# A routed expert layer: every token through every expert, or tokens sorted by expert through memory

## The chip, the cores and the metric

One core of one Trainium2 chip runs the whole program. The metric is the device time of one execution in microseconds (us); three executions were timed. PE is TensorE, DVE VectorE, ACT ScalarE, POOL GpSimd, SP SyncE.

## The reference, cut to what matters

Two layers over x of shape (4, 512, 128): 4 batches of 512 tokens with 128 channels. Each layer adds an attention-like part and a feed-forward part to x. Layer 0's feed-forward part is a routed mixture of 64 experts and two shared halves:

```python
xn = _layernorm(x)
x = x + _L0_attn_ref(xn, ...) + _L0_ffn_ref(xn, ...)
# _L0_ffn_ref: T = 2048 tokens, H = 128, I = 88, E = 64, TOP_K = 8
rw = _route(x, gate_w, gate_bias)        # (T, 64), 8 non-zero weights in a row
expert_out = vmap(lambda g, u, d: silu(x @ g.T) * (x @ u.T) @ d.T)(Wg, Wu, Wd)
routed = einsum('eth,te->th', expert_out, rw)
shared = silu(x @ Sg.T) * (x @ Su.T) @ Sd.T        # inner width 176
# layer 1: windowed attention (64 keys in the window, the nearest 32 chosen,
# 8 heads) and a dense feed-forward part with ternary weights
```

Only 8 of 64 experts have a weight for a token. The route picks 4 of 8 groups of experts, then 8 experts.

## The kernel before

**Experts.** The inner columns of all experts and of the shared part are laid side by side and cut into NF = 46 blocks of 128 columns a batch, 184 expert steps in all. A step takes all 512 tokens of the batch. `high` (L1367, ScalarE) rounds the step's gate and up weights to fp32r (`Whi`), `split` (L1660, GpSimd) makes the rest (`Wlo`). `experts` (L534, TensorE) runs three fp32r matmuls of 512 columns for the gate (`bank_G`) and three for the up projection (`bank_U`): high by high, high by low, low by high. `silus` (L1379, ScalarE), `products` (L882, VectorE) and, where a block belongs to routed experts, a multiplication with the routing weights (`weights` L890 on VectorE, `tiles` L1670 on GpSimd) make a product tile `S`. `downs` (L549) multiplies it in fp32 with `WdT` and adds all 46 results of a batch in `bank_A`. `spread` (L587, L1431) makes the routing weight of each row from `RW` by a matmul with a selector. Both PSUM banks of gate and up are doubled, and `S` has five tiles. The weights (9 MB) are loaded once and stay in SBUF.

**Other work.** `route` (L563, L955, L1401, L1679) is layer norm, gate, group choice and top 8 of a batch. `attend` is layer 0's attention. When a batch's experts are done, `sums` (L1392) copies `bank_A` to `mo`, and `head` (L712, L1176, L1510) adds it to x and starts layer 1: layer norm, queries, distances. `choose` (L1258, VectorE) finds the 32 nearest of 79 keys in 8 groups of 4 tiles: four rounds of MAX8 and MATCH_REPLACE8. `weights` of GpSimd (L1750), `turns` and `gather` apply them; `dense_up` and `dense_down` are layer 1's feed-forward part.

**Order.** Each engine has one queue. The order of its work is a string in `ORDER`; each letter takes the next piece of one part (`weave`, L144). In "pe", e is half an expert step and m a down matmul; in "dve", e is a product, k a round of `choose`, y a piece of `route`. Waits are on counting semaphores, and an engine waits in order: a piece that waits holds up all that stands behind it.

```python
for k in ORDER[engine]:
    next(parts[k], None)
```

Of the kernel before, what the change touches and what calls it, by code (L numbers as in the profile page):

```python
# [5 lines left out]
F = mybir.dt.float32  # L6
FR = mybir.dt.float32r
# [8 lines left out]
NF = 46  # L16
NR = 44
# [3 lines left out]
TQ = 16  # L21
# [13 lines left out]
BLOCK = 11  # L35
LAG = 3
RING = 5
WRING = 3
CHUNKS = [2, 4, 8, 16, 16]

ORDER = {
    "sp":
        "sssssss",
    "pe":
        "yeyeyeeemeeaeaemaayeeaseeeseeameesmaeesemmmemmeeeemeemumaeeaeeaumeeeueaueemyeeymmmymeeeeemmeeemmeeee"
        "mmeeeemeeemeeeemyemesmeeseememeemsmeemeeeemeemeeeemmsemeeeememeemeeeemyemeymmeemeeeehymeeeemmmemeeme"
        "mheeheeeehmeehhmmeeymeemhmhmeeheeeakeekadeademdeeemeaemmdeadeematmeeteadmeedememmtedteeeemeetmmeeete"
        "mtmmeteemmeetemmmeeeemteaeeetmmtameaeeeteetememameemmseeeeesmeeseeetseeemhtmytmeeetymmtemhteheyeeemm"
        "emeheemememhheeemyehemhmheaeeaeeeemkdekedaedeemeadeammdaedateeeteemmmmedemmeetmmeeetdeeeemmeateamema"
        "eeemmteeteaeeemmesmtestmesemteeeetmestmmeeeememeeeemmeeeetemeamthmmteeeeeamtheatmaehtaeeeteatemmamee"  # L50
        "meheemhheeeemeemmhehmehaekeekmeedeadeedmememamdeamdeeetfemtdefeemmdeemmfeteetdemeeeeeemteememeetmete"
        "mmetmeetmeeeetmmeeetemtmeeetmeemetmmeeeeeemmtmmthvtvvtfhthfthvhvhfhhhvkddkxdfvfvddtvfvtddtvfdtfvfvfv"
        "vfttvttvtxfttfvttvtvxttxtttttt",
    "dve":
        "yyycyyyyyyyyyyeycyyyyyyeayyyayyyyyyeecyyyyeeyamyeemamaemeemaaeuuaumeuemeuuauuuuemeaemeyeymeeyyyyyyym"
        "eeyyyyyymeeyyymeyeyymeemeyyyyemeeyymeemeemeemeemeemeeeemeeyymeehhyyyymheyyeyyyhhmeeymyeyyhyeyyyyymeh"
        "hehhmeyehmehehahmeahemekkkemkkkkakekekakkmekkekkmgekeamagekmaeekkgkmkegekkemekekmkagekkgemekkekkgkmk"
        "keeakmeekmkgeayeyyekemeeygymeehghhmehhgyyyemgyyyyyeyyyyyyyhemeyeyyymyeyhhhemhehyhaemeehmeahehmekkkkk"
# [93 lines left out]
def full(bank):  # L152
    return f"{bank}_filled"


def empty(bank):
    return f"{bank}_emptied"


def uses():  # L160

    table, count = {}, {}

    def add(bank, *key):
        table[key] = (bank, count.get(bank, 0))
# [19 lines left out]
    for k in range(4):  # L185
        add("X0", "sp", 0, k)
# [1680 lines left out]
```

## Time and profile before

| what | value |
|---|---|
| median of 3 executions | 679.23 us (678.14 to 679.41) |
| span of the profiled execution | 676.3 us |
| PE, DVE, ACT, POOL busy | 638.7, 545.1, 444.6, 365.4 us |
| DMA | 15.81 MB, almost all in the first 50 us |
| granted TensorE clock, mean | 0.996 |

The profile is one execution; its span runs from the first to the last instruction. The time of that execution itself is not given apart from the span; the median of the timed ones is 2.9 us above it. Busy is the time in which an engine had an instruction in work. An fp32 matmul stands as two records in the trace, an fp32r one as one. The ends of matmuls are modelled, so the starts of following ones tell the pace better than durations.

### The profile page before, as it was taken

The numbers are of one execution on the slowest core, as the hardware profiler recorded it, in microseconds if no ns is written. First come the engines' busy times: TensorE is split into PE (matmuls) and PEld (weight loads), VectorE is DVE, ScalarE is ACT, GpSimd is POOL, SyncE is SP. The second block draws the span as 40 slices with busy tenths as digits, with TensorE's granted clock in tenths as the row PEclk, the third lists the DMA queues.
The fourth block names the chain that finished last, engine by engine and source line by source line (L and its number), as shares of the span: only waits on it lengthen the run. The fifth ranks groups of instructions, "written<-read, shape, count | busy, mean of one in ns | idle before, by whom it ended". The sixth has DMA issues, their size and how long they took to land.

```text
span 676.3 us, 14256 instructions
## 1 busy us (share of the span) xinstructions
PE 638.7 (94%) x4792; PEld 430.7 (64%) x4792; DVE 545.1 (81%) x2461; ACT 444.6 (66%) x802; POOL 365.4 (54%) x448
## 2 busy tenths in 40 slices
PE   4887999999999999999999999999999999998886
PEld 3544766667656666767567567666567776675675
DVE  5987778645975999997976899965485999967997
ACT  3674454646787957448587786455888956467953
POOL 2278366566462787665452886653763576621220
PEclk9999999999999999999999999999999999999999
DMA  8940000000000000000000000000000000000000
GB/s 297 392 131 1 0 1 0 1 0 1 0 1 1 2 2 1 1 1 1 2 0 2 2 1 2 1 1 1 1 1 1 2 1 1 1 1 17 18 18 17
DMA packets 12968, 15.81 MB, mean 23 GB/s; under 512 B 1728, under 2 KB 10832, under 8 KB 12384
## 3 DMA queue, kind: packets, MB, share of 16 engines
q1 hardware_dynamic: 12896, 14.91, 6.3%
q8 instruction: 38, 0.62, 0.4%
q14 instruction: 34, 0.28, 0.1%
HBM read 13.85 MB, written 1.05 MB: 22 GB/s over the span
## 4 chain that ended last, share of the span: by engine, by line
PE 61%; DVE 24%; ACT 7%; POOL 4%; issue 3%; DMA 0%; DVEq 0%; POOLq 0%; ACTq 0%
PE bank_A L522 17%; PE bank_U L522 14%; PE bank_G L522 14%; PE bank_X L522 14%; DVE Wk L1278 6%; DVE m L1275 5%; DVE S L859 4%; DVE GWk L859 2%; POOL PR L1654 2%; ACT L1350 1%; PE bank_X L531 1%; ACT Ed L1345 1%; PE bank_X L825 1%; ACT PR L1345 1%; ACT L1345 1%
## 5 line engine op out<-in xcount | busy, mean ns | idle before, releaser
L1654 POOL TENSOR_TENSOR Wlo<-Wgu,Whi 128x256 fp32r<-128x256 f32 x184 | 134.9, 743 | 119.5 <-ACT Whi L1345 116.5
L522 PE MATMUL bank_A<-S,WdT 128*128 128x512 f32 x346 | 172.2, 599 | 0.2 <-POOL S L1654 0.2
L1654 POOL TENSOR_TENSOR S<-S,Rb 128x512 f32<-128x512 f32 x84 | 108.6, 1294 | 72.0 <-DVE S L859 71.4
L859 DVE TENSOR_TENSOR S<-S,bank_U 128x512 f32<-128x512 f32 x173 | 116.6, 684 | 37.5 <-PE bank_U L522 23.3
L1345 ACT ACTIVATE Whi<-Wgu 128x256 fp32r<-128x256 f32 x184 | 73.0, 413 | 53.0 <-PE bank_U L522 48.5
L522 PE MATMUL bank_G<-xH,Whi 128*128 128x512 f32 x184 | 94.7, 515 | 8.0 <-POOL Wlo L1654 3.8
L522 PE MATMUL bank_U<-xH,Whi 128*128 128x512 f32 x184 | 93.4, 508 | 1.6 <-DVE wT L859 1.1
L522 PEld LDWEIGHTS bank_A<-S,WdT 128*128 128x128 f32 x346 | 61.7, 189 | 34.6 <-issue 21.4
L1278 DVE MATCH_REPLACE8 Wk<-m,Wk 128x79 f32<-128x79 f32 x384 | 82.2, 226 | 0.0
L1345 ACT ACTIVATE bank_G<-bank_G 128x512 f32<-128x512 f32 x83 | 48.4, 583 | 42.9 <-PE bank_G L522 42.6
L1345 ACT ACTIVATE S<-bank_G 128x512 f32<-128x512 f32 x90 | 53.7, 596 | 34.3 <-PE bank_G L522 27.5
L859 DVE TENSOR_TENSOR S<-Rb,bank_G 128x512 f32<-128x512 f32 x83 | 56.4, 680 | 22.5 <-ACT bank_G L1345 17.6
L522 PE MATMUL bank_U<-xH,Wlo 128*128 128x512 f32 x184 | 72.9, 396 | 0.0
L522 PE MATMUL bank_G<-xH,Wlo 128*128 128x512 f32 x184 | 72.9, 396 | 0.0
L522 PE MATMUL bank_G<-xL,Whi 128*128 128x512 f32 x184 | 72.8, 396 | 0.0
L522 PE MATMUL bank_U<-xL,Whi 128*128 128x512 f32 x184 | 72.7, 395 | 0.0
L1275 DVE MAX8 m<-Wk 128x8 f32<-128x79 f32 x384 | 63.9, 228 | 0.0
L522 PEld LDWEIGHTS bank_G<-xH,Whi 128*128 128x128 f32 x184 | 34.7, 189 | 34.7 <-issue 17.2
L522 PEld LDWEIGHTS bank_U<-xH,Whi 128*128 128x128 f32 x184 | 34.7, 189 | 23.8 <-issue 8.9
L1345 ACT ACT_TABLE_LOAD x38 | 48.8, 1283 | 0.7
L1350 ACT ACT_TABLE_LOAD x35 | 44.9, 1283 | 6.5 <-DVE mv L926 4.4
L1654 POOL TENSOR_TENSOR Wk<-Ed,Wk 128x316 f32<-128x316 f32 x31 | 26.8, 863 | 37.1 <-DVE Wk L1278 36.9
(294 smaller groups left out, 1176.0 us busy)
## 6 DMA issues: line engine op xcount, KB each, us to landing
Wgu<-in_Wgu SPq DMA_DIRECT2D x2, 2048.0 KB, 14.4
xs<-in_x SPq DMA_DIRECT2D x4, 256.0 KB, 6.0
wqk<-in_w_qkv SPq DMA_DIRECT2D x1, 1024.0 KB, 6.9
Wgu<-in_Wgu SPq DMA_DIRECT2D x1, 1024.0 KB, 9.5
out<-xs SPq DMA_DIRECT2D x3, 256.0 KB, 2.3
Wgu<-in_Wgu SPq DMA_DIRECT2D x1, 512.0 KB, 4.7
wout<-in_w_out SPq DMA_DIRECT2D x1, 512.0 KB, 8.1
wvT<-in_wvT SPq DMA_DIRECT2D x1, 512.0 KB, 9.2
```

The costliest lines, as they stand in the source:

```text
L522: return engine.matmul(dst, lhsT, rhs, start=start, stop=stop)
L531: p = engine.transpose(t[0:rows, 128 * i:128 * i + 128], src3[:, i, :], ident)
L825: p = engine.transpose(t[:, 128 * i:128 * i + 128], Wm[s][:, i, :], ident)
L859: return engine.tensor_tensor(dst, a, b, op)
L1275: top[i] = own(engine.max(w8[:, i, 8 * r:8 * r + 8], v[:, i, :]))
L1278: p = engine.match_replace(wk[:, i, :], w8[:, i, 8 * r:8 * r + 8], v[:, i, :], TAKEN)
L1345: return engine.activation(dst, src, f, bias=bias, scale=scale, accum_out=acc)
L1350: engine.preload_act_table_set(LNEXP)
L1654: return engine.tensor_tensor(dst, a, b, op)
```

## The change

A batch's tokens are sorted by expert through device memory, and each expert works on its own tokens only, in fp32.

- Every expert has 64 fixed places (SLOT) in a buffer `XS` of 8192 rows; tokens beyond 64 go to extra tiles of 64 places, as many as 63. `XS` and `YS` exist twice.
- `route` on VectorE ranks each token among those of its expert with small matmuls (`rank`), and works out 8 row numbers (`rows`) and 8 weights (`wsel`) for each token. `rows` is an index tile for GpSimd.
- `sends` on GpSimd scatters the normed rows: 32 indirect transfers a batch, each of 128 rows of 512 bytes. `XS` is cleared once at the start (4 MB each).
- An expert step now takes 512 places, that is 8 tiles of one expert each. A batch has 2 shared steps, 8 steps over the fixed places and 8 over extra tiles: STEPS = 18, 72 in all, whatever the routing. A step loads 256 KB of `XS` (`slots_in`, SyncE), transposes it (`slot_turns`), multiplies each 64 tokens as the stationary operand with 176 gate and up columns of their expert, makes silu times up, transposes the result (`hidden_turns`), multiplies with the down weights (128 columns a tile), copies it out (`results`) and stores it to `YS` (`slots_out`).
- The weights of 60 experts stay in SBUF. Those of the other 4 and of the extra tiles are streamed by SyncE into a ring of 16 (`weights`): 68 tiles of 152 KB a batch. For an extra tile the expert's number is read into registers by SyncE.
- `gets` on GpSimd gathers the results, 32 indirect transfers a batch, into 8 landing tiles, and `joins` on VectorE adds each with its weight to x. A batch's gathers wait until all its 16 steps are stored; its layer 1 waits until all 32 are joined.
- `bank_G0`, `G1`, `U0`, `U1` and `A` now hold gate and up halves, transposes and results, each one deep. The fp32r splits, `spread`, `RW`, `Rb`, the weight products and `sums` are gone. ORDER is new in all queues, with 407 pieces on SP where there were 7.

```diff
-NF = 46
-NR = 44
+SHARED = 2
+QUADS = 16
+STEPS = SHARED + QUADS
+SLOT = 64
+GUD = 2 * NI + C
+ROWS = 2 * NE * SLOT
+RES = 60
+RING = 16
+LAND = 8
 ...
+            def slots_in():
+                for m in range(B * QUADS):
+                    n = step_of(m)
+                    b = n // STEPS
+                    yield
+                    sp.wait_ge(*scattered(b))
+                    if m >= 2:
+                        sp.wait_ge(full(bank("xt", step_of(m - 2))), nth("xt", step_of(m - 2)) + 1)
+                    load(loaded(m)[0], xq[m % 2][:, :, :],
+                         XS[b % 2][slots_of(n):slots_of(n) + 512, :].rearrange("(j p) c -> p j c", p=128))
 ...
+                    if k >= RING:
+                        sp.wait_ge("down", owner[k - RING][0] + 1)
+                    if spill(n):
+                        if t % 4 == 0:
+                            sp.wait_ge(empty(bank("rank", b)), nth("rank", b) + 1)
+                            _, at = nc.values_load_multi_w_load_instructions(
+                                erow[0:1, b, e:e + 4], engines=[engine.engine], min_val=0, max_val=(NE - 1) * C,
                                skip_runtime_bounds_check_because="a count of at most 63 experts, times 128")
+                        src = d["WE"][bass.ds(at[t % 4], C), :]
 ...
             def experts():
                 for n in range(total):
-                        mm(t[:, :], Whi[w][:, at:at + 128], xH[:, :], True, False)
-                        mm(t[:, :], Whi[w][:, at:at + 128], xL[:, :], False, False)
-                        mm(t[:, :], Wlo[w][:, at:at + 128], xH[:, :], False, True).then_inc(
+                            for i in range(2):
+                                for h in range(2):
+                                    at, w = 128 * (2 * k + i) + SLOT * h, 2 * (2 * k + i) + h
+                                    weight_here(pe, n, w)
+                                    p = mm(t[SLOT * h:SLOT * (h + 1), 2 * NI * i:2 * NI * (i + 1)],
+                                           xqT[routed(n) % 2][:, at:at + SLOT], weight(n, w)[:, 0:2 * NI])
 ...
             def downs():
+                        for w in range(8):
+                            i, h = w // 2, w % 2
+                            p = mm(t[SLOT * h:SLOT * (h + 1), 128 * i:128 * i + 128], hT[:, SLOT * w:SLOT * (w + 1)],
+                                   weight(n, w)[0:NI, 2 * NI:])
 ...
             def products():
+                        dve.wait_ge("silu", 2 * n + k + 1)
+                        if n:
+                            dve.wait_ge(full(bank("ht", n - 1)), nth("ht", n - 1) + 1)
+                        emptied(tt(hs[:, 2 * k:2 * k + 2, :], sg[:, 2 * k:2 * k + 2, :], u, ALU.mult), key, n)
+            def joins():
+                        dve.wait_ge(f"got{n % LAND}", 16 * (n // LAND + 1))
+                        stt(x, land[:, n % LAND, :], wsel[:, b, i, k:k + 1], x, ALU.mult, ALU.add).then_inc(
 ...
             def route(b):
+                t = filled("rank", b)
+                a = own(ts(rk[:, 0:1], t[0:NE, 320:321], 1.0, 1.0 / SLOT, ALU.max, ALU.mult))
 ...
+                ts(rows[:, b, :], pick8[:, :, :].rearrange("p i k -> p (i k)"), -1.0 / KEY, 1.0 / KEY, ALU.mult,
+                   ALU.add).then_inc(sems("rows"), 1)
+                    for k in range(8):
+                        last[i] = own(stt((ta, tb)[i % 2][:, 64 * k:64 * k + 64], sfc[:, at], pick8[:, i, k:k + 1], sc[:, at],
+                                          ALU.is_equal, ALU.mult, acc=wsel[:, b, i, k:k + 1]))
 ...
-            def split(n):
-                tt(Wlo[w][:, :], Wgu[:, n % NF, :], Whi[w][:, :].bitcast(F), ALU.subtract).then_inc(sems("wlo"), 1)
+            def sends():
+                            po.wait_ge("rows", b + 1)
+                            po.wait_ge(f"cleared{r}", 16)
+                            engine.indirect_dma_start(
+                                out=XS[r], out_offset=bass.IndirectOffsetOnAxis(ap=rows[:, b, at:at + 1], axis=0),
+                                in_=xns[r][:, i, :], in_offset=None).then_inc(sems(scattered(b)[0]), 16)
+            def gets():
+                        for k in range(2):
+                            po.wait_ge(*stored(k, b))
+                        if n >= LAND:
+                            po.wait_ge("joined_y", n - LAND + 1)
+                        engine.indirect_dma_start(
+                            out=land[:, n % LAND, :], out_offset=None, in_=YS[b % 2],
+                            in_offset=bass.IndirectOffsetOnAxis(ap=rows[:, b, at:at + 1], axis=0)).then_inc(
+                            sems(f"got{n % LAND}"), 16)
```

The new order, by letters. On POOL, i is a scatter, m a gather, q a piece of layer 1; it begins "cyaiiiiiaaiiyaiiiaiaiiaiiaiii". From batch 0's first gather on it takes turns: 32 gathers, 32 scatters of batch 2, gathers of batch 1, scatters of batch 3, gathers of batch 2 and, after the last step, of batch 3. On DVE, the first joins of batches 0 to 3 stand behind the products of steps 20, 38, 56 and 72, the last of batches 0 to 2 behind those of steps 30, 50 and 67. Of `choose`, the 80 pieces of batches 0 and 1 stand ahead of the last product; the joins of batch 3 stand among the 40 pieces of batch 2. On PE, 17 of 44 pieces of `attend`, the routes of batches 0 and 1 and batch 0's shared steps stand ahead of the first sorted step; all of `dense_down` and most of batch 2's layer 1 stand behind the last. On ACT, the order switches the activation table 50 times, before 74 times.

## Rows read from the trace of the kernel before

**Rows 1.** The page: busy time by engine, and the chain that ended last
```profile
PE 638.7 (94%) x4792; PEld 430.7 (64%) x4792; DVE 545.1 (81%) x2461; ACT 444.6 (66%) x802; POOL 365.4 (54%) x448
...
PE 61%; DVE 24%; ACT 7%; POOL 4%; issue 3%; DMA 0%; DVEq 0%; POOLq 0%; ACTq 0%
PE bank_A L522 17%; PE bank_U L522 14%; PE bank_G L522 14%; PE bank_X L522 14%; DVE Wk L1278 6%; DVE m L1275 5%; DVE S L859 4%; DVE GWk L859 2%; POOL PR L1654 2%; ACT L1350 1%; PE bank_X L531 1%; ACT Ed L1345 1%; PE bank_X L825 1%; ACT PR L
```

**Rows 2.** Windows: width, busy time by engine, clock, DMA share, GB/s
```profile
0.00:40.00 40.00, 26.93 (x107) 18.07 (x108) 30.03 (x108) 22.64 (x38) 13.65 (x23) 1.00 0.91 325
...
100.00:600.00 500.00, 494.26 (x3521) 326.27 (x3520) 408.74 (x1819) 338.49 (x603) 300.05 (x367) 1.00 0.01 1
600.00:677.00 77.00, 62.25 (x894) 49.62 (x892) 61.10 (x449) 52.46 (x106) 14.24 (x18) 0.96 0.05 16
```

**Rows 3.** Timeline of TensorE, one expert step, then two short stretches: start, duration, count
```profile
133.15 1.02 PE L522 MATMUL bank_A<-S,WdT 128*128 128x512 f32 x2
133.61 0.79 PE L522 MATMUL bank_G<-xH,Whi 128*128 128x512 f32 x1
134.24 0.39 PE L522 MATMUL bank_G<-xL,Whi 128*128 128x512 f32 x1
...
135.40 1.02 PE L522 MATMUL bank_A<-S,WdT 128*128 128x512 f32 x2
...
227.38 1.08 PE L522 MATMUL bank_X<-PR,cst 128*64 128x512 f32 x4
...
282.50 1.95 PE L522 MATMUL bank_X<-PR,wvT 128*128 128x128 f32 x16
284.20 0.48 PE L522 MATMUL bank_G<-xH,Whi 128*128 128x512 f32 x1
```

**Rows 4.** Groups by form on ScalarE
```profile
L1345 ACT ACTIVATE Whi<-Wgu 128x256 fp32r<-128x256 f32 x184 | 73.0, 413 | 53.0 <-PE bank_U L522 48.5 <-DMA WdT<-in_WdT 1.3
L1345 ACT ACTIVATE S<-bank_G 128x512 f32<-128x512 f32 x90 | 53.7, 596 | 34.3 <-PE bank_G L522 27.5 <-PE bank_A L522 6.4
L1345 ACT ACT_TABLE_LOAD x38 | 48.8, 1283 | 0.7
L1345 ACT ACTIVATE bank_G<-bank_G 128x512 f32<-128x512 f32 x83 | 48.4, 583 | 42.9 <-PE bank_G L522 42.6
```

**Rows 5.** Groups by form on VectorE: busy, mean ns of one
```profile
L859 DVE TENSOR_TENSOR S<-S,bank_U 128x512 f32<-128x512 f32 x173 | 116.6, 684 | 37.5 <-PE bank_U L522 23.3 <-ACT S L1345 12.1
L1278 DVE MATCH_REPLACE8 Wk<-m,Wk 128x79 f32<-128x79 f32 x384 | 82.2, 226 | 0.0
L1275 DVE MAX8 m<-Wk 128x8 f32<-128x79 f32 x384 | 63.9, 228 | 0.0
L859 DVE TENSOR_TENSOR S<-Rb,bank_G 128x512 f32<-128x512 f32 x83 | 56.4, 680 | 22.5 <-ACT bank_G L1345 17.6 <-PE bank_A L522 4.8
...
L1278 DVE MATCH_REPLACE8 Wk<-m,Ed 128x79 f32<-128x79 f32 x128 | 27.4, 226 | 0.0
L1275 DVE MAX8 m<-Ed 128x8 f32<-128x79 f32 x128 | 21.1, 226 | 8.1 <-ACT Ed L1345 8.1
...
L859 DVE TENSOR_TENSOR xs<-xs,bank_X 128x128 f32<-128x128 f32 x12 | 3.4, 280 | 0.5 <-PE bank_X L522 0.3
```

**Rows 6.** Groups by form on GpSimd
```profile
L1654 POOL TENSOR_TENSOR Wlo<-Wgu,Whi 128x256 fp32r<-128x256 f32 x184 | 134.9, 743 | 119.5 <-ACT Whi L1345 116.5 <-DVE hg L867 2.6
L1654 POOL TENSOR_TENSOR S<-S,Rb 128x512 f32<-128x512 f32 x84 | 108.6, 1294 | 72.0 <-DVE S L859 71.4
L1654 POOL TENSOR_TENSOR Wk<-Ed,Wk 128x316 f32<-128x316 f32 x31 | 26.8, 863 | 37.1 <-DVE Wk L1278 36.9
L1654 POOL TENSOR_TENSOR Wm<-Wk,sm 128x316 f32<-128x316 f32 x31 | 22.1, 714 | 8.0 <-PE bank_U L825 3.4 <-issue 1.4 <-PE bank_X L825 0.6
L1654 POOL TENSOR_TENSOR z<-z,rq 128x512 f32<-128x512 f32 x12 | 12.7, 1060 | 2.6 <-DVE rq L1115 1.1 <-DVE rq L1119 1.0 <-DVE z L859 0.4
L1654 POOL TENSOR_TENSOR PR<-GWk,wqk 128x256 f32<-128x256 f32 x16 | 11.3, 738 | 13.1 <-PE bank_X L522 13.1
```

**Rows 7.** Timeline of the SyncE queue: issues, start and duration
```profile
0.73 0.43 SPq L450 DMA_DIRECT2D xs<-in_x  x1
...
39.61 0.42 SPq L450 DMA_DIRECT2D dec<-in_dec  x1
```

**Rows 8.** The page: DMA issues, KB each, us to landing; queue q1
```profile
q1 hardware_dynamic: 12896, 14.91, 6.3%
...
out<-xs SPq DMA_DIRECT2D x3, 256.0 KB, 2.3
...
out<-xs SPq DMA_DIRECT2D x4, 64.0 KB, 1.5
```

**Rows 9.** Timeline of VectorE: end of the first routing, and one operation twice
```profile
6.80 1.12 DVE L864 TENSOR_SCALAR xn<-xs,mv,lnv 128x128 f32<-128x128 f32 x4
...
27.34 0.18 DVE L1072 RECIPROCAL rsum<-rsum 128x4 f32<-128x4 f32 x1
...
39.59 2.38 DVE L864 TENSOR_SCALAR xn<-xs,mv,lnv 128x128 f32<-128x128 f32 x4
```

**Rows 10.** Timeline of ScalarE and VectorE: the last batch after its experts
```profile
596.65 0.60 ACT L1345 ACTIVATE mo<-bank_A 128x512 f32<-128x512 f32 x1 [2.46 <-PE bank_A L522]
...
620.36 0.67 DVE L1275 MAX8 m<-Ed 128x8 f32<-128x79 f32 x4 [2.59 <-ACT Ed L1345]
```

More of the change, by code:

```diff
@@ L157, in empty, with shared, routed, step_of @@
     return f"{bank}_emptied"
+def shared(n):
+    return n % STEPS < SHARED
+def routed(n):
+    return n // STEPS * QUADS + n % STEPS - SHARED
+def step_of(m):
+    return m // QUADS * STEPS + SHARED + m % QUADS
+def spill(n):
+    return routed(n) % 2 == 1
+def quad(n):
+    return routed(n) % QUADS // 2
+def slots_of(n):
+    return (ROWS // 2 if spill(n) else 0) + 8 * SLOT * quad(n)
+def streamed():
+    table = {}
+    for m in range(B * QUADS):
+        n = step_of(m)
+        for t in range(8):
+            if spill(n) or 8 * quad(n) + t >= RES:
+                table[n, t] = len(table)
+    return table
 def uses():
@@ L701, in routes @@
                     yield from route(b)
-            def spreads():
-                for b in range(B):
-                    for k in range(4):
-                        yield from spread(b, k)
             def attends():
@@ new lines, in route @@
+                dve.wait_ge("ej", b + 1)
+                a = own(stt(sfc[:, :], ta[:, 0:256], -KEY, place, ALU.mult, ALU.add))
+                dve.wait_ge(*a)
+                for i in range(NT):
+                    a = own(engine.max(pick8[:, i, :], sfc[:, NE * i:NE * i + NE]))
+                dve.wait_ge(*a)
+                ts(rows[:, b, :], pick8[:, :, :].rearrange("p i k -> p (i k)"), -1.0 / KEY, 1.0 / KEY, ALU.mult,
+                   ALU.add).then_inc(sems("rows"), 1)
+                yield
@@ new lines, in silus @@
+            def silus():
+                for n in range(total):
+                    for k, key in enumerate("gu"):
+                        yield
+                        t = filled(key, n)
+                        if n:
+                            sc_.wait_ge(empty(bank(key, n - 1)), nth(key, n - 1) + 1)
+                        v = t[:, 0:4 * NI].rearrange("p (j w) -> p j w", j=2)[:, :, 0:NI]
+                        act(sg[:, 2 * k:2 * k + 2, :], v, ACT.Silu).then_inc(sems("silu"), 1)
+                    if n == total - 1:
+                        logarithms()
@@ L1635, in ends @@
                     emptied(act(x[:, i, :], t[:, 0:128], ACT.Copy), "dec", B - 1, i)
-            def spreads(b):
-                for k in range(4):
-                    yield from spread(b, k)
             def every(part):
@@ L1760, in weights @@
                     po.wait_ge("zeroed", 2)
+                    for r in range(2):
+                        po.wait_ge(f"cleared{r}", 16)
                     if g >= 2:
```

716 lines of the change are left out of this document (377 added, 339 removed).

## Prediction

> **What bounds the kernel now.** I read the page's busy times and chain first. TensorE is busy 638.7 of 676.3 us and holds 61% of the chain that ended last; VectorE is next with 545.1 us and 24% [rows 1]. The windows place this: from 100 to 600 us TensorE works 494 of 500 us, so nothing else sets that stretch. Only the last 77 us differ: there VectorE holds the end [rows 2]. The timeline then prices a step. From one down matmul at 133.15 us to the next at 135.40 us are 2.25 us: six fp32r matmuls 0.23 us apart and one fp32 matmul of about 0.86 us [rows 3]. 184 steps make 414 us, two thirds of TensorE's work. The change replaces just this work, and hands a part of it to GpSimd, SyncE and the DMA engines, which have almost nothing to do after 50 us.
>
> **TensorE.** Eight fp32 matmuls of 128 columns took 1.95 us, 0.244 each [rows 3]. A sorted step has two groups of four transposes, 2 x 0.98 = 1.96 us. Its eight gate and up matmuls have 176 columns and only 64 stationary columns. The row for that form is the pair of 512 columns into the two column halves: 1.08 us for both, where one full-width matmul takes 0.86 [rows 3]. So the halves overlap. Scaled by columns a pair costs 0.37 us, four pairs 1.5; down, with 128 columns, four pairs cost 1.1. A sorted step is thus 4.55 us, 64 of them 291 us; a shared step (1.2 + 0.98 + 0.98) 3.1 us, eight 25 us. That is 316 against 414 us. `spread` and the transposes of `mo` and of the weights go too, about 14 us. TensorE falls to about 526 us. [...]
>
> **VectorE.** Away go 116.6 + 56.4 us of products and weightings [rows 5] and about 22 us of the early ones and of small operations. New are 144 products of 176 columns at 0.33 us (between 0.28 for 128 and 0.68 for 512 columns, [rows 5]), 48 us; 128 joins at 0.29, 37 us; 4 shared adds, 3 us; and about 14 us more routing a batch, 56 us (32 small masked sums of 0.25 us and some ten operations on 256 columns). 545 - 195 + 144 = 494 us.
>
> **ScalarE.** Away go 73.0 + 53.7 + 48.4 us [rows 4] and some 16 of small copies; 24 table loads of 1.283 us fewer are 31 us. New are 200 copies of 512 columns at 0.6 and 144 silus at 0.33, 167 us. 445 - 222 + 167 = 390 us. Neither engine becomes the bound on average.
>
> **SyncE and the DMA engines.** An issue on SyncE takes 0.43 us, 0.47 with its gap [rows 7]. 272 streamed weights and 128 places in and out are 188 us. 68 fetches of four registers have no row: at least nothing, at most a landing of 2.3 us each [rows 8], 156 us. I take half, 266 us in all, under the 413 us in which they lie. Bytes: 51.7 MB of weights, 33.6 in and out, 16.8 scattered and gathered, 8.4 cleared, 7 others, 117.5 MB. At the 325 GB/s of the first 40 us [rows 2] that is 362 us. By packets (12896 took 6.3% of 16 x 676.3 us, 53 ns each, [rows 8]) some 160,000 would take 530 us; the new ones are mostly 512 bytes, smaller than the mean of 1156, so this is an upper end. Both lie under the total, but the cover is thin in the sorted stretch.
>
> **GpSimd.** It loses 134.9 + 108.6 us [rows 6] and keeps about 115. It gains 256 indirect transfers. What one costs the engine is the disputed number; no row shows an indirect transfer or any DMA from GpSimd. From below: an issue on SyncE, 0.43 us [rows 7]. From above: the engine is held for a whole landing, 1.5 us for 64 KB and 2.3 for 256 KB [rows 8]. I take 1.3 us, nearest to the 64 KB row, less something for the flight that it need not attend. Per batch 64 of them and 16 us of other work (q pieces, (26.8 + 22.1)/4 = 12.2, [rows 6]) are 99 us. A batch of TensorE's window is 413/4 = 103 us. So GpSimd just keeps up, and above 1.36 us it does not.
>
> [...]
>
> **The sum, along the path.** (1) Batch 0's routing ends at 27.5 us now [rows 9]. About 4 us of products and fp32r preparation go from ahead of it; marks, ranks, three crossings between engines and the row numbers add about 8: 31 us. Clearing `XS` (4.2 MB behind 3 MB) is done by then at 325 GB/s. (2) 32 scatters, 42 us, with `attend`'s 10 us between them in the same queue, then a landing and a load of places, 4 us: the first sorted step starts at 87 us. Before, the first expert step needed no routing. (3) TensorE's other work is 639 - 414 - 14 = 211 us. About 30 lie ahead of 87 us and 82 behind the last step (the last window's 62 [rows 2], and 20 of batch 2's layer 1), so 99 us fall in the window, with 291 + 19 us of steps: 409 us at 98.9% busy as from 100 to 600 us [rows 2], 413 us. The last step ends at 500 us. (4) Behind it lie batch 3's gathers and batch 2's `choose`. `choose` costs (82.2 + 63.9 + 27.4 + 21.1)/4 = 49 us a batch [rows 5], with 32 joins and the context products 62 us; GpSimd needs 3 + 42 + 13 = 58 us beside it. 62 us. (5) Batch 3's layer 1, from `mo` at 596.65 us to the end at 676.3 [rows 10], less 2.3 us for `mo` itself: 77 us. Sum 87 + 413 + 62 + 77 = 639 us, set against the span of 676.3; with the 2.9 us between that span and the median, **642 us, said as 640**. So 98 us of TensorE's steps are saved, and some 50 are given back in waiting at the two ends.
>
> **Rivals.**
> *A. GpSimd sets the pace; slower.* Each 0.1 us above 1.36 us costs 3.2 us at the start, 16 us over the 160 transfers of gathers 0 to 2 and scatters 2 and 3, which stand in one queue and turn about, and 3.2 at the end: about 22 us. It decides from 1.53 us a transfer (640 + 39). At 1.9 us the time is near 760. For it: turns in one in-order queue, each batch waiting for all 32. Against: an issue costs SyncE only 0.43 us.
> *B. The halves do not overlap in this form.* Then gate and up cost 8 x 0.30 = 2.4 us and down 1.95: 1.8 us a step, 64 x 1.8/0.989 = 116 us more, 755 us. Against it stands the overlapping pair [rows 3].
> *C. One bank each stalls the steps.* A step's banks pass PE, ACT, DVE, PE, ACT, PE one deep; before, gate and up had two banks and five tiles. A step of 6.4 us on average is the planned pace (413/64, with other work between); if crossings leave TensorE idle 10% of the window, 40 us come on top: 680, no change. For it: VectorE's `choose` holds its queue 1.4 us a round.
> *D. Cheap transfers, quick steps.* With 0.9 us a transfer and pairs bound by the slower of two, 4.0 us a step: 13 us and 35 us less, 590.
> *E. The lock.* The same four operations on VectorE took 1.12 us with GpSimd idle and 2.38 us beside its subtractions [rows 9], so the two share something. GpSimd's issuing may be held up likewise: at most by as much as such operations last, some 20 us over the run; 660 us. [...]
>
> **Chances.** The forecast with E 0.38, D 0.15, A 0.27, B 0.05, C and similar losses of queues planned with other costs 0.15 (a third of it faster, the rest slower or same). The range takes D at the low end and A up to 1.9 us: 585 to 770. The likeliest case's own range is 610 to 665. A measurement of this kernel tells about 0.2% from no change. Faster 0.59, same 0.02, slower 0.39.
>
> **What would show it right or wrong.** Between starts of scatters in GpSimd's queue: 1.3 us. First transpose of places at 87 us. 4.6 us of TensorE a sorted step, pairs of 64-column matmuls 0.37 us apart. Busy: TensorE 526, VectorE 494, ScalarE 390 us. In the window, TensorE's idle put down to transposes waiting for loads of places would mean A, to VectorE's products or ScalarE's copies C, full and slow matmuls B. Joins of batch 3 should end beside batch 2's `choose`; if VectorE waits there for landings, A. What would break the forecast most is a transfer dearer than 1.53 us, or a crossing through memory (store, wait for all, gather) that costs a batch tens of us more than counted.

## The result: 835.6 us on the chip of the record, 686.4 us on another

The changed kernel took 835.58 us (median of 4, 833.84 to 838.49) beside 679.32 us for the kernel before on the same chip: ratio 1.2293, 95% interval 1.2257 to 1.2329. The prediction was 640 us with a range of 585 to 770: the time lies 66 us above the top of the range, and the change made the kernel slower where it was forecast to make it faster.

That is not the whole result. The same file, run again beside the experiments, took 833.35 us on a second chip (chip 7) and 686.42 us on a third (chip 10; ratio 1.0081, 1.0051 to 1.0112), while the kernel before had medians of 678.4 to 679.7 us beside every group. Medians are over all timed executions, ratios and intervals over the fast ones alone: of the eight on chip 10 three stood apart at 693 to 695 us, and the other five have a median of 685.87 us. About 150 us of the loss thus come and go with the chip. The experiments show that only taken together; how they misled one by one is told below.

The page of the changed kernel on the chip of the record: busy times, the clock granted in 40 slices, the DMA engines, and the chain that ended last by engine.

```profile
PE 588.1 (70%) x6064; PEld 442.5 (53%) x6064; DVE 485.8 (58%) x2788; ACT 375.0 (45%) x727; POOL 359.6 (43%) x405
...
PEclk9655659959888985887886999588899787769585
DMA  8898204838741673543553875236777211100000
...
PE 46%; DVE 14%; issue 13%; ACT 10%; another core or an unknown queue 8%; DMA 4%; SPq 3%; POOL 1%; DVEq 0%; ACTq 0%; POOLq 0%
```

No engine is busy above 70%, where TensorE was at 94% before [rows 1]; 13% of the chain is "issue", time in which an engine waited for nothing that the profile shows. That word is the trail. The windows up to the first copy of sorted places by ScalarE, up to the last result of a step, and behind it:

```profile
0.00:122.00 122.00, 64.76 (x282) 47.32 (x282) 73.19 (x344) 21.02 (x37) 51.66 (x63) 0.65 0.68 231
122.00:660.00 538.00, 409.61 (x4367) 306.35 (x4369) 286.04 (x1543) 280.95 (x551) 248.99 (x273) 0.84 0.55 160
660.00:836.70 176.70, 113.69 (x1419) 88.87 (x1415) 126.62 (x902) 73.02 (x141) 58.95 (x69) 0.72 0.07 21
```

Predicted were 87, 413 and 139 us for these three (the 87 for the first transpose of places, which starts 2 us ahead of that copy). The groups that answer to the prediction's prices, from the page:

```profile
L1823 POOL DMA_INDIRECT land<-YS,rows x128 | 122.8, 959 | 92.7 <-DVE xs L981 45.7
L1810 POOL DMA_INDIRECT XS<-xn,rows x128 | 125.8, 983 | 50.5 <-issue 48.6
L973 DVE TENSOR_TENSOR hs<-sg,bank_G 128x176 f32<-128x176 f32 x144 | 47.2, 333 | 153.0 <-ACT sg L1493 82.2
...
L981 DVE SCALAR_TENSOR_TENSOR xs<-land,wsel,xs 128x128 f32<-128x128 f32 x128 | 52.6, 434 | 0.3
```

An indirect transfer holds GpSimd 0.96 to 0.98 us, and in a run of them the next follows after another 0.30: 1.27 us each, where 1.3 was predicted. So the disputed number was right, and the time still came out wrong. The timelines of TensorE and of GpSimd show where (start, duration, and in brackets the idle time ahead and what ended it):

```profile
77.65 1.97 PE L612 MATMUL bank_X<-Ed,z 64*64 64x128 f32 x16
...
324.67 1.32 PE L612 MATMUL bank_X<-Ed,z 64*64 64x128 f32 x9
327.63 0.37 PE L612 MATMUL bank_X<-Ed,z 64*64 64x128 f32 x1 [1.64 <-issue]
329.07 0.37 PE L612 MATMUL bank_X<-Ed,z 64*64 64x128 f32 x1 [1.06 <-issue]
331.22 0.37 PE L612 MATMUL bank_X<-Ed,z 64*64 64x128 f32 x1 [1.78 <-issue]
332.62 0.37 PE L612 MATMUL bank_X<-Ed,z 64*64 64x128 f32 x1 [1.04 <-issue]
334.72 0.70 PE L612 MATMUL bank_X<-Ed,z 64*64 64x128 f32 x3 [1.73 <-issue]
```

```profile
328.52 0.98 POOL L1810 DMA_INDIRECT XS<-xn,rows  x1 [0.30 <-issue]
329.80 0.97 POOL L1810 DMA_INDIRECT XS<-xn,rows  x1 [0.30 <-issue]
331.07 0.97 POOL L1810 DMA_INDIRECT XS<-xn,rows  x1 [0.30 <-issue]
334.00 0.97 POOL L1810 DMA_INDIRECT XS<-xn,rows  x1 [1.96 <-issue]
```

"<-issue" marks an idle time for which the profile shows no wait. These matmuls belong to one piece of `attend`, and no wait stands between them. Batch 0's pass of the same piece, in the first line of the fence, took 1.97 us for its 16 records, 0.11 us from one to the next on average. The single ones of the later pass, deep in a run of scatters, start 1.4 to 2.2 us apart; in what follows this is called the crawl. The windows of other such stretches show TensorE, VectorE and ScalarE all at rest while GpSimd issues:

```profile
80.20:85.40 5.20, 0.00 (x0) 0.00 (x0) 0.00 (x0) 0.03 (x1) 3.98 (x5) 0.50 0.17 56
167.60:174.80 7.20, 0.00 (x0) 0.00 (x0) 0.00 (x0) 0.00 (x0) 5.55 (x6) 0.67 0.40 132
368.80:375.60 6.80, 0.03 (x1) 0.00 (x0) 0.00 (x0) 0.00 (x0) 5.28 (x6) 0.69 0.18 58
```

In the first of these the others wait for TensorE. ScalarE's next copy needs the 16 records of matmuls that begin at 77.65 us, and it starts at 85.37, 7.7 us later; on chip 10 (`again2`) the same copy starts 2.0 us after the first of the same records. So the signal of matmuls that had started came late too.

### The profile page after: what moved, and what is told of

Same layout as the page of the kernel before. It is cut to its first block, busy times and chain, and to the rows that moved or that the text cites. A ratio compares the mean times of both kernels' runs of the same rounds, so it can differ in the third digit from the quotient of the medians.

```text
span 836.7 us, 18072 instructions
## 1 busy us (share of the span) xinstructions
PE 588.1 (70%) x6064; PEld 442.5 (53%) x6064; DVE 485.8 (58%) x2788; ACT 375.0 (45%) x727; POOL 359.6 (43%) x405
## 2 busy tenths in 40 slices
DMA packets 136495, 117.78 MB, mean 141 GB/s; under 512 B 12251, under 2 KB 127811, under 8 KB 136275
## 3 DMA queue, kind: packets, MB, share of 16 engines
q0 software_dynamic: 8192, 16.79, 6.8%
## 4 chain that ended last, share of the span: by engine, by line
PE 46%; DVE 14%; issue 13%; ACT 10%; another core or an unknown queue 8%; DMA 4%; SPq 3%; POOL 1%; DVEq 0%; ACTq 0%; POOLq 0%
PE bank_X L612 17%; PE bank_G L612 10%; PE bank_A L612 9%; PE bank_U L621 6%; DVE Wk L1424 3%; SPq L489 3%; DVE m L1421 2%; DMA Wr<-in_WE 2%; ACT Ed L1493 2%; DVE hg L981 1%; ACT PR L1493 1%; DVE hf L981 1%; PE bank_U L612 1%; DVE xs L981 1%
## 5 line engine op out<-in xcount | busy, mean ns | idle before, releaser
L1823 POOL DMA_INDIRECT land<-YS,rows x128 | 122.8, 959 | 92.7 <-DVE xs L981 45.7
L1810 POOL DMA_INDIRECT XS<-xn,rows x128 | 125.8, 983 | 50.5 <-issue 48.6
L973 DVE TENSOR_TENSOR hs<-sg,bank_G 128x176 f32<-128x176 f32 x144 | 47.2, 333 | 153.0 <-ACT sg L1493 82.2
L612 PE MATMUL bank_G<-Wr,xqT 128*64 128x176 f32 x544 | 68.4, 350 | 19.3 <-issue 11.7
L1493 ACT ACTIVATE sg<-bank_G 128x176 f32<-128x176 f32 x144 | 44.6, 316 | 78.9 <-PE bank_G L612 59.2
L621 PE MATMUL bank_U<-cst,xq 128*128 128x128 f32 x256 | 46.9, 311 | 22.7 <-ACT xqT L1493 11.2
L621 PE MATMUL bank_U<-cst,hs 128*88 128x128 f32 x288 | 52.1, 310 | 14.4 <-DVE hs L973 13.6
L612 PE MATMUL bank_G<-WE,xqT 128*64 128x176 f32 x480 | 53.4, 347 | 4.7 <-issue 2.4
L981 DVE SCALAR_TENSOR_TENSOR xs<-land,wsel,xs 128x128 f32<-128x128 f32 x128 | 52.6, 434 | 0.3
L612 PE MATMUL bank_A<-Wr,hT 88*64 88x128 f32 x544 | 42.6, 301 | 7.0 <-ACT yq L1493 4.7
```

The source lines that it names most:

```text
L612: return engine.matmul(dst, lhsT, rhs, start=start, stop=stop)
L621: p = engine.transpose(t[0:rows, 128 * i:128 * i + 128], src3[:, i, :], ident)
L973: return engine.tensor_tensor(dst, a, b, op)
L981: return engine.scalar_tensor_tensor(dst, a, s, b, op0, op1, accum_out=acc)
L1493: return engine.activation(dst, src, f, bias=bias, scale=scale, accum_out=acc)
L1810: engine.indirect_dma_start(out=XS[r], out_offset=bass.IndirectOffsetOnAxis(ap=rows[:, b, at:at + 1], axis=0), in_=xns[r][:, i, :], in_off ...
```

## The experiments

Kernels were run in groups of up to four, each group on one chip, with the kernel before beside them (in the expectations, "call" means such a group). `none`, `dummy`, `nostream`, `pad`, `fetchonly`, `static`, `nostreamtail` and the three small kernels were timed once each. The chip stands in the last column; it turned out to be the column that matters.

| kernel | us | chip |
|---|---|---|
| changed, the record | 835.6 | not given |
| none, dummy | 674.4, 706.6 | 10 |
| ring4096, nostream | 683.1, 671.8 | 10 |
| again (= changed), pad | 833.4, 836.8 | 7 |
| fetchonly, static | 825.0, 830.8 | 7 |
| micro2048, micro4096 | 143.3, 141.7 | 1 |
| ring3072 | 686.7 | 1 |
| nostreamtail, micromany | 897.1, 283.6 | 3 |
| nostream4096 | 825.7 | 3 |
| again2 (= changed), ring4096b | 686.4, 684.9 | 10 |
| paced, replanned | 684.1, 655.0 | 10 |

**First group: is it the transfers, and how?** `none` leaves the transfers out and keeps their places, waits and semaphores:

```
-  engine.indirect_dma_start(...).then_inc(sems(scattered(b)[0]), 16)
+  engine.sem_inc(sems(scattered(b)[0]), 16)
   (gets likewise; land is cleared once)
```

> Both kinds of indirect transfer are left out: in place of each GpSimd only adds 16 to the transfer's semaphore, at the same place of its queue and behind the same waits; the places of the memory tables keep zeros and the joins add cleared tiles, so the routed experts' part of the output is left out. All steps, loads, stores, joins and weights stay. Theory Q (GpSimd's time in its one queue, 256 x 1.28 = 328 us, and the turns in that queue are what is lost) and theory D (a run of transfers slows the other engines as well) both expect about 680 us: first sorted step near 75 us (122 less some 40 of scatters), window 430, tail 165. Theory S (the steps' own crossings, one bank each, and TensorE's half clock) expects over 770 us, since nothing of that is touched.

`dummy` puts a GpSimd operation of the same length there:

```
+  one = cst[0:1, 0:128].unsqueeze(1).to_broadcast([1, GT, 128])
+  po.wait_ge(*own(tt(dmy[0:1], one, one, ALU.subtract)))
+  engine.sem_inc(sems(scattered(b)[0]), 16)
```

> As the run without transfers, but in place of each indirect transfer GpSimd does one subtraction of 512 columns on one partition and waits for itself, about 1.3 us, the same time as a transfer's place in its queue; no descriptors and no bytes. The routed part of the output is left out as there. Theory Q expects the changed kernel's time nearly whole, 815 to 836 us. Theory D, that transfers one behind another hold up the other engines' waits and matmuls, expects it 40 to 100 us below 836, and no stretch in which all three other engines stand. Theory S expects 836.

`ring4096` changes one number at the end of the file:

```
-  ..., num_devices=1, dynamic_dma_scratch_size=2048)
+  ..., num_devices=1, dynamic_dma_scratch_size=4096)
```

This number is called the size of the ring, in bytes, in what follows; what the ring holds is shown by no trace. Theory R, a guess of mine, is that a run of transfers fills it, so that the next has to wait: with the larger ring it expects transfers 1.0 us apart in place of 1.28, and 30 to 70 us less for the kernel.

> [...] All the others expect the same spacing of 1.28 us and 836 us within 1%.

`nostream` lets the extra tiles read resident weights:

```
-  if spill(n) or 8 * quad(n) + t >= RES:
+  if not spill(n) and 8 * quad(n) + t >= RES:
-  return WE[:, 8 * quad(n) + t, :]
+  return WE[:, (8 * quad(n) + t) % RES, :]
```

> The extra tiles take weights that lie in SBUF already (those of the same quad), so 256 of the 272 weight loads and all 64 fetches of registers on SyncE are left out; the extra tiles' part of the output is computed with other experts' weights. A theory W (SyncE's issues and fetches, and 47 MB of weights of 118 MB, hold the steps) expects 60 us or more off, near 770 us. Theories Q, D and S expect less than 20 us, 816 to 836 us.

Measured: 674.35, 706.59, 683.10 (ratio 1.002, 0.9984 to 1.0056) and 671.81 us. Against the 835.6 us of the record all four remedies seemed to work, each nearly whole, which is odd: a loss of 150 us cannot be taken away whole by each of two unrelated remedies. `none` took the time that theories Q and D had (680 us), but its first sorted step stood at 106 us and not near 75. `dummy` spoke against Q and went D's way, but it fell 129 us where D had 40 to 100. `nostream` fell 164 us, where theory W, which had most, expected some 65. But the larger ring did not change the spacing of transfers, which was what theory R said it would do (0.99 and 0.96 us busy, and 0.30 to the next, as before). I took the ring for the cause all the same. What I had not done was to run the changed kernel itself in this group.

**Second group: the ring or the loads?** `again` is the changed kernel; `pad` keeps the ring and moves the tensors (`+ pad = sb("pad", [128, 512])` ahead of `cst`); `fetchonly` loads the extra tiles' weights from `d["WE"][e * C:(e + 1) * C, :]` after the fetch; `static` drops the fetch too. Theory R now says that with a ring of 2048 bytes a run of transfers stops the whole core. It and its rivals all expect `again` within 0.5% of 835.6 us, and stretches of 2 to 7 us in which TensorE, VectorE and ScalarE all stand.

> The changed kernel itself once more, as the base for the three beside it. [...] If it were near 683, the difference would be the chip's and not the ring's.

> The ring stays at 2048 bytes of a partition, and 2048 unused bytes are put ahead of the first tensor, so that each tensor lies where it lies with the ring of 4096. Theory R expects 836 us: only the ring counts. A theory L (places of tensors in SBUF are what counted) expects 683.

> Ring 2048. The 64 fetches of registers stay, but the extra tiles' weights are loaded from fixed addresses (those of the same quad; so the extra tiles' part of the output is computed with other experts' weights). The bytes and the count of loads are those of the changed kernel. A theory Y, that the loads whose address comes from a register are what meets GpSimd's small ring, expects near 675 us. A theory W (bytes, packets and the count of SyncE's loads beside GpSimd's transfers) expects 836; theory F (the fetches) expects 836 too.

> As the run before it, and without the register fetches too; bytes and loads stay. Theories Y and F expect near 675 us, theory W 836.

Measured: 833.35, 836.84, 824.96 and 830.80 us. The four executions of `again` spread from 818.3 to 839.8 us, so the differences are no more than noise. The places of tensors, the register fetches and the register addresses are not it; this is a comparison within one chip and it holds. It seemed to leave the ring, together with the weight loads.

**Third group: the cost by itself.** A small kernel of its own, whose five stretches each begin when all engines have ended the one before. Their core:

```
PHASES = ("", "p", "w", "pw", "dw")      # p: scatters, w: weight loads, d: subtractions
PE:   96 fp32 matmuls of 128 columns, no waits
ACT:  wait hop_d >= n;     ping = copy(pong); hop_a += 1     (30 times)
DVE:  wait hop_a >= n + 1; pong = ping * 1.0; hop_d += 1     (30 times)
POOL: 20 x indirect_dma_start(XS <- xs, rows)
```

> The disputed cost by itself, in place of the model (the output is a copy of the input). Five stretches, each begun by all engines together: (1) nothing beside, (2) 20 scatters of 128 rows back to back on GpSimd, (3) 36 weight loads of 152 KB on SyncE, (4) both, (5) the loads and 20 subtractions of 512 columns on GpSimd. In each, ScalarE and VectorE hand 64 columns to and fro 60 times, each waiting for the other, and TensorE does 96 fp32 matmuls that wait for nothing. Ring 2048 bytes. Theory R (the full ring stops the other engines' waits) expects a hop of about 0.2 to 0.3 us in stretches 1, 3 and 5, perhaps 2, and 1 us or more in 4, and TensorE's matmuls slower in 4 as well. A theory M, that memory traffic of scatters beside loads does it whatever the ring, expects the same in 4 with either ring.

> The same with a ring of 4096 bytes. Theory R expects stretch 4 like stretch 3, hops of 0.2 to 0.3 us; theory M as slow as with 2048.

> The changed kernel with a ring of 3072 bytes of a partition, between the two tried. Theory R with a ring that fills by degrees expects a time between, near 750 us; if what counts is that one transfer more than the two or three under way finds room, about 685 us.

Measured: both small kernels behave alike, 143.3 and 141.7 us, but for one thing: with 2048 bytes GpSimd pauses for 1.94 us behind the 14th of the 20 scatters of stretch 2, and with 4096 it does not. From the starts of ScalarE's copies a hand-over takes 0.26 us alone and beside loads, 0.32 beside scatters, 0.30 (0.29 with the larger ring) beside both, 0.47 beside GpSimd's subtractions. No crawl with a ring of 2048 bytes. The 3072 ring gave 686.71 us (1.0101, 1.0071 to 1.0131). Theory R fell in the small kernel and seemed to hold in the large one, again without the changed kernel beside it; I then looked for something fixed in the whole program.

**Fourth group: the program as a whole?** `nostreamtail` adds 256 loads of 4 bytes behind the last store to `nostream`; `micromany` adds 400 to the small kernel; `nostream4096` joins two remedies of the first group.

> Ring 2048, without the weights of the extra tiles as in the run of that name (671.8 us), but 256 loads of 4 bytes are put at the very end of SyncE's queue, behind the last store, so that the program has again as many loads as the changed kernel. Theory P (something fixed for the whole program by its count of loads and the small ring) expects the waits to stretch from the first scatter on: first sorted step near 120 us in place of 110 and the last result of a step near 650 us, with some 110 us of small loads behind the end. Theory T (the weight loads while they run beside the transfers) expects all up to the last store as in the run without them: last result of a step near 513 us, and a time of 672 plus some 110.

> Both remedies together: ring 4096 and the extra tiles' weights left out (their part of the output is computed with other experts' weights). If one cause stands behind both they do not add, and the time is that of the run without the weights, 665 to 675 us; what is left against 683 us is then the price of the streamed weights by themselves, about 10 us. If they are two causes it falls well below, to 600 us or less.

> The five stretches of the small kernel with ring 2048 again, with 400 loads of 4 bytes behind them all on SyncE's queue. Theory P expects hops of 1 us and more in stretches 2 and 4, where they were 0.32 and 0.30 us; theory T expects the hops as they were, and some 170 us more at the end.

Measured: 897.12, 825.74 (1.2137, 1.2083 to 1.2191) and 283.60 us. Two things that each took 150 us away in the first group took nothing away together, and loads that had not yet been issued seemed to slow what ran before them: the last result of a step came at 639.8 us in `nostreamtail` and at 513.7 in `nostream`. I know of no mechanism for that. Sorted by chip instead of by kernel the results fall into place: on chips 10 and 1 the medians of the full-size kernels with transfers are 672 to 687 us, on chips 7 and 3 they are 825 us or more. And the small kernel now shows the crawl bare. The windows of stretch 2 (scatters alone), 41 to 51 us, on chip 1 (`micro2048`) and on chip 3 (`micromany`), the same instructions in both; columns are TensorE's matmuls and weight loads, VectorE, ScalarE, GpSimd with their counts, then clock, DMA share and GB/s:

```profile
41.00:51.00 10.00, 10.00 (x92) 10.00 (x91) 3.99 (x14) 3.33 (x13) 6.54 (x7) 1.00 0.14 48
```

```profile
41.00:51.00 10.00, 1.93 (x6) 1.68 (x7) 4.11 (x14) 3.50 (x14) 6.35 (x7) 0.54 0.13 46
```

92 records of matmuls against 6, while ScalarE and VectorE hand over 14 times in either and GpSimd issues the same 7 transfers. The timeline of TensorE on chip 3 is that of the large kernel again:

```profile
43.14 0.37 PE L82 MATMUL bank<-xs 128*128 128x128 f32 x1 [1.75 <-issue]
45.26 0.37 PE L82 MATMUL bank<-xs 128*128 128x128 f32 x1 [1.74 <-issue]
46.69 0.37 PE L82 MATMUL bank<-xs 128*128 128x128 f32 x1 [1.06 <-issue]
48.81 0.37 PE L82 MATMUL bank<-xs 128*128 128x128 f32 x1 [1.75 <-issue]
```

It set in at 38.9 us, when seven transfers had been issued (75 records from 31 to 41 us, where chip 1 had 92). The two small kernels differ in chip and in the 400 loads at the end, so their difference alone does not name the cause. But one execution on chip 3 holds its own comparison. Stretch 2 has scatters and no loads, stretch 3 has loads and no scatters, and TensorE has 192 records to do in each:

```profile
30.70:70.90 40.20, 28.00 (x191) 26.03 (x190) 9.09 (x30) 7.66 (x30) 19.31 (x20) 0.75 0.10 34
71.20:92.40 21.20, 21.20 (x192) 21.20 (x192) 5.86 (x30) 7.69 (x30) 0.00 (x0) 1.00 0.88 265
```

40.2 us beside scatters, 21.2 beside loads that move eight times as much; chip 1 needs 21.4 for stretch 2. Scatters and loads together (stretch 4) take 37.6 us, nothing beside (stretch 1) 23.5, loads and subtractions (stretch 5) 21.4. So on that chip it is the transfers, and not memory traffic as such. Two other explanations can be looked up in the same trace. The clock is not the cause: it is granted at 1.00 from 31.0 to 41.0 us, when the crawl has already begun, and falls behind it (0.57 from 39.0 to 58.5 us). Fetching of instructions is not it either: all 440 packets of the DMA engines from 39 to 58 us are the scatters' (q0, 0.89 MB), and none is of an instruction queue. It is thus TensorE's own progress that transfers stop; how they do it stays open.

**Fifth group: chip against ring, the pile-up, and the order.** `again2` and `ring4096b` are the files of `again` and `ring4096`. `paced` keeps at most three transfers under way:

```
+  if j >= 3:
+      po.wait_ge(f"sent{r}_{(j - 3) % 4}", 16 * (8 * (b // 2) + (j - 3) // 4 + 1))
   ...
+  if q >= 3:
+      po.wait_ge(f"got{(n - 3) % LAND}", 16 * ((n - 3) // LAND + 1))
```

`replanned` has other strings in `ORDER` and nothing else. The pieces of each part stay in their sequence; only how the parts are woven differs.

> The changed kernel, unchanged, beside the ring of 4096 on one and the same chip. So far every run of one call agreed with the others of its call: chips 10 and 1 gave 672 to 687 us whatever the ring, chips 7 and 3 gave 825 to 837 us whatever the ring. Theory K (the chip decides, the ring and the weights do nothing) expects this run and the next within 1% of each other, both near 683 or both near 833. Theory R (the ring) expects 835 here and 683 there.

> Ring 4096 once more. Theory K expects the time of the run before it within 1%; theory R 683 us on any chip.

> Ring 2048; each indirect transfer first waits until the one three before it has landed (the scatters' semaphore becomes four for that), so that no more than three are under way. Nothing is left out. On a chip where TensorE crawls beside runs of transfers: theory B, that the crawl comes from transfers piling up (it began five or more transfers into a run), expects most of the 150 us back, under 730 us; if each transfer does it by itself, 820 us or more. On a chip where TensorE does not crawl: within 10 us of the unchanged kernel, since a landing takes about 2.5 us and three in flight allow one each 1.2 us.

> The changed kernel with other orders of the pieces in the five queues and nothing else; found by replaying the queues with the durations of the run with ring 4096 (steps as measured: transposes 0.45, gate and up 0.6 each, down 0.87 us, a transfer 1.275, a hand-over 0.12), where the old order gives 677 us and this one 630. Theory O (what is left between 683 and the 640 predicted is mostly the order of the queues, planned with other costs) expects 635 to 655 us on a chip without the crawl, below both kernels, and some 40 us less than the unchanged kernel on one with it. If queues' order is not it, the same time as the unchanged kernel.

Measured, all on chip 10: 686.42 (1.0081, 1.0051 to 1.0112), 684.86 (1.0042, 1.0005 to 1.0079), 684.12 (1.0048, 1.0020 to 1.0076) and 655.04 us (0.9615, 0.9561 to 0.9669). Changed kernel and larger ring differ by 0.2% in their medians and by 0.4% in their ratios: theory K holds and theory R is dead. `paced` costs nothing (its scatters land 3.7 us after their issue in the median; the 2.5 us of its expectation is what the gathers of `nostream` took), but on this chip there is no crawl that it could cure; whether it would on the others stays open. `replanned` beats both kernels on this chip, by 24 us and by 31 us; it stands at the upper edge of what was expected of it, 635 to 655 us.

## Why the prediction was wrong, step by step

**The step that failed on the chip of the record** is one that the prediction never wrote as a term: it let the 256 transfers cost GpSimd's own queue (99 us a batch under TensorE's 103) and took the work beside them at its old prices. Its rival E asked whether VectorE holds GpSimd up, for 20 us; none asked whether GpSimd's transfers hold TensorE up. The windows of the changed kernel without the crawl (`ring4096`, chip 10; `again2` shows the ring plays no part) against those above give the size:

```profile
0.00:106.90 106.90, 59.71 (x282) 43.43 (x282) 72.19 (x344) 21.03 (x37) 52.18 (x63) 0.72 0.78 264
106.90:524.50 417.60, 365.94 (x4370) 277.17 (x4370) 288.16 (x1543) 280.69 (x551) 250.15 (x273) 0.95 0.70 206
524.50:681.10 156.60, 105.32 (x1413) 82.70 (x1413) 126.71 (x902) 73.16 (x141) 58.90 (x69) 0.75 0.08 23
```

In place of nothing, the crawl costs 15 us ahead of the first step, 120 in the window and 20 behind it. VectorE, ScalarE and GpSimd are busy for the same time in both to within 1.6 us; only TensorE's grew, from 531.0 to 588.1 us: a record that stands alone counts 0.37 us where one of 16 in a row counts 0.12 (the timeline of `bank_X<-Ed,z` above), and the clock granted in the window is 0.84 on average and not 0.95. Why some chips do this is not known. That it is the chip, and not something that passes with the hour, rests on all kernels of a group going the same way and on one repetition, of chip 10, nearly two hours apart; chips 1, 3 and 7 were met once each.

The rest is what went wrong without the crawl: 681.1 us against 639, which is 20 us at the start, 5 in the window and 18 at the end.

**(1) and (2), the start: 87 us predicted, 107 measured without the crawl.** The path was wrong. Without any indirect transfer (`none`) ScalarE's first copy of sorted places still starts at 106.40 us, with them at 106.89; the scatters of batch 0 are not what the first step waits for. TensorE is busy 60 of these 107 us at a clock of 0.72, in `attend`, routing and shared pieces that stand ahead in its queue; most of its waits there are for VectorE (31 us) and for GpSimd's arithmetic (11 us). The last of them, 3.1 us for GpSimd's `PR`, is in the piece directly ahead of the first transpose of places, which starts at 104.86 us. I had followed GpSimd's queue alone. With another order it is 102.6.

**(3), the window: 413 predicted, 417.6 measured,** so the number is right by luck: errors cancel. Steps are cheaper than priced. TensorE's timeline in `ring4096` at full clock:

```profile
149.17 0.82 PE L612 MATMUL bank_G<-Wr,xqT 128*64 128x176 f32 x8
149.82 1.04 PE L612 MATMUL bank_A<-Wr,hT 88*64 88x128 f32 x16
150.79 0.66 PE L621 MATMUL bank_U<-cst,xq 128*128 128x128 f32 x4
151.29 0.60 PE L621 MATMUL bank_U<-cst,hs 128*88 128x128 f32 x4
151.82 0.82 PE L612 MATMUL bank_G<-Wr,xqT 128*64 128x176 f32 x8
152.56 1.16 PE L612 MATMUL bank_X<-Ms,xT 128*128 128x128 f32 x8
```

From start to start: four transposes 0.50 and 0.53 us (0.98 predicted), gate and up 0.65 and 0.74 (1.5 for both: right, the halves overlap, rival B is out), down 0.97 (1.1). That is 3.4 us a sorted step and not 4.55, and 3.6 by the medians of all steps in which these groups follow each other whole; 64 of them are 63 to 74 us less. That 8 of 64 experts still do not make an eighth of TensorE's work shows in the same numbers: `XS` has 8192 places for the 4096 rows of a batch, an fp32 matmul of 512 columns took about 0.86 us before where an fp32r one took 0.23 [rows 3], and of the 3.4 us of a step 1.03 are transposes. The transposes I had priced by eight fp32 matmuls of [rows 3], x16 in 1.95 us; here each fp32 transpose is one record and each fp32 matmul two (x4 for four transposes and x16 for eight down matmuls in the fence), so that row had priced them at twice their cost. On the other side TensorE was busy 366 of 417.6 us, 88% and not 98.9%: 52 us idle, 18 of them waiting for VectorE's products and 12 for loads of places and weights. This is rival C, near its predicted size (10% of the window, 40 us). That banks one deep and queues planned with other costs make it is argued and shown only in small part: `replanned`, below, still leaves 45 us idle there.

**(4) and (5), the end: 139 predicted, 156.6 measured.** The last join stands at 591.5 us, 67 us behind the last step (62 predicted), and 89.6 us follow it (77 predicted). A join took 0.455 us and not 0.29, 5 us over the 32 of the last batch. TensorE's clock in this stretch is 0.75, where it was 0.96 in the last 77 us before [rows 2]; how many of the 12.6 us that makes, no run shows.

What the streamed weights cost is small: 671.8 us without them against 683.1 and 686.4 on the same chip, 11 to 15 us; `nostream` is a single execution, and those of `ring4096` spread from 675.0 to 687.1, so this is a hint and no more.

**Busy times** were right for the other engines: VectorE 485.8 against 494, ScalarE 375.0 against 390, DMA 117.78 MB against 117.5, the transfer 1.27 us against 1.3, the product 0.333 against 0.33. TensorE's 531.0 us without the crawl against 526 is luck: the steps are 63 to 74 us cheaper, and the other work is that much dearer, 59.7 us ahead of the first step where 30 were predicted and 105.3 behind the last where 82 were. The prediction priced that work as it ran before, at a clock of 0.96 to 1.00 [rows 2]; here the clock is 0.72 and 0.75 in those two stretches, a term that it did not have. A slip without effect: the fetches of registers are 64, not 68.

GpSimd's 1.27 lies below the 1.36 where rival A begins, and A did not happen: on chip 10 the transfers with all their effects cost 9 to 12 us (674.4 without, in one execution, 683.1 and 686.4 with), little more than the spread. D, quick steps, was half right and its gain was eaten by C.

E, that VectorE's work holds GpSimd's issuing up, has no cost that the spacing shows: 0.97 us busy and 0.30 to the next, with VectorE busy for 72% of the run (`ring4096`), and 0.96 and 0.30 in the small kernel. It is VectorE that is slower. The joins without transfers and with GpSimd's subtractions in their place, from the groups of `none` and of `dummy`:

```profile
L981 DVE SCALAR_TENSOR_TENSOR xs<-land,wsel,xs 128x128 f32<-128x128 f32 x128 | 48.5, 403 | 0.0
```

```profile
L982 DVE SCALAR_TENSOR_TENSOR xs<-land,wsel,xs 128x128 f32<-128x128 f32 x128 | 69.2, 563 | 0.0
```

403 ns alone, 455 beside transfers (`ring4096`), 563 beside subtractions of nearly the same length (1.21 us from one to the next), which cost the kernel 32 us (706.6 against 674.4) where real transfers cost 9 to 12. On a chip without the crawl the stand-in was a worse neighbour than the thing that it stood for.

**The order of the queues** gave back 31 of the 46 us that lay between 686.4 and the 640 predicted on chip 10. The page and the windows of `replanned`:

```profile
PE 519.8 (79%) x6064; PEld 390.2 (60%) x6064; DVE 490.8 (75%) x2788; ACT 375.1 (57%) x729; POOL 362.6 (55%) x405
...
DVE 27%; PE 19%; ACT 11%; issue 9%; POOL 8%; DMA 6%; SPq 2%; DVEq 0%; ACTq 0%; POOLq 0%
```

```profile
0.00:102.60 102.60, 60.21 (x282) 41.69 (x282) 71.25 (x328) 21.40 (x37) 51.60 (x63) 0.70 0.80 269
102.60:511.00 408.40, 363.22 (x4438) 272.42 (x4438) 297.22 (x1588) 284.50 (x559) 251.92 (x274) 0.97 0.72 212
511.00:655.60 144.60, 96.37 (x1345) 76.14 (x1345) 122.29 (x875) 69.22 (x135) 59.03 (x69) 0.80 0.09 25
```

4 us at the start, 9 in the window and 12 at the end against `ring4096`'s profiled execution, and VectorE now leads the chain where TensorE did (42% there). The order was found by a replay of the five queues with the durations of `ring4096`, which gave 630 us for it and 677 for the old one; the gain came out at about two thirds of that. On a chip with the crawl this order was not run.

## What to carry to other kernels

Run the unchanged kernel beside every remedy, on the same chip: four remedies looked like cures here because they ran on another chip than the kernel that they were to cure. A small kernel whose stretches differ in one neighbour each carries its own comparison, whatever the chip. Before a kernel leans on GpSimd's indirect transfers, look for a stretch in which matmuls without waits start microseconds apart, on more than one chip; engine time alone does not price them. Price a step from start to start of the same form, one record or two, and when the costs of the pieces change, plan the queues anew: on chip 10 that was worth 31 us, where the change by itself lost 7.

## What the runs showed of the hardware that was not expected

- On chips 3 and 7, and on that of the record, TensorE nearly stops beside a run of GpSimd's indirect transfers, some six or seven transfers into it: 6 records of matmuls in 10 us against 92 on chip 1, 40.2 us for 192 records beside scatters against 21.2 beside loads on the same chip (`micromany`). It lets up when GpSimd pauses or ends (21 records from 50.93 to 59.93 us, behind a pause of 1.94 us that ends at 50.40). VectorE and ScalarE handing over to each other do not slow, 0.32 us on either chip. In the runs on chips 1 and 10 it does not occur. The kernel before, which has no such transfer, has medians of 678 to 680 us beside all of them.
- A run of 64 KB indirect transfers has one every 1.27 us with a ring of 2048 or 4096 bytes, with or without weight loads beside it, but for a pause now and then. One pause goes with the ring: 1.94 us behind the first 14 in the small kernel with 2048 bytes, on chip 1 and on chip 3, and none with 4096. It did not show in the time of the large kernel on chip 10 (686.4 and 684.9 us).
- A hand-over between ScalarE and VectorE of 64 columns takes 0.26 us alone, 0.32 beside indirect transfers and 0.47 beside GpSimd's subtractions of 512 columns.
